# Weight tails from GpSimd to VectorE, the scale row from VectorE to ScalarE, and the integer matmul of each first tile one pair later

**Trace summary.** How to read it: one execution, slowest core, us unless ns; L and a number is a source line. 1 busy time by engine, 2 the same in 40 slices (tenths; PEclk the granted TensorE clock), 3 DMA queues, 4 the chain that set the end, 5 groups by cost and what they waited for, 6 DMA issues and landing times.

```text
span 1613.8 us, 30559 instructions; the slowest of 8 cores (1606.4 to 1613.8 us)
## 1 busy us (share of the span) xinstructions
PE 1504.0 (93%) x9912; PEld 971.3 (60%) x9912; DVE 1271.5 (79%) x1974; ACT 819.6 (51%) x1416; POOL 812.7 (50%) x432
## 2 busy tenths in 40 slices
PE   4576999999999999999999999999999999999965
PEld 3434656666666666666656666666666666656622
DVE  6888777788777778877877788787777877777775
ACT  4435445454554545555545554554555545445445
POOL 5553455545554555564545545554545564554540
PEclk9797999999999999999999999999999999999988
DMA  8234132223313223232132332222223222132221
GB/s 279 92 92 113 53 92 59 86 92 79 86 61 91 81 64 92 79 92 85 61 92 62 83 92 80 86 66 86 84 61 93 79 93 85 60 92 53 66 66 53
DMA packets 107516, 135.67 MB, mean 84 GB/s; under 512 B 79712, under 2 KB 79712, under 8 KB 106976
## 3 DMA queue, kind: packets, MB, share of 16 engines
q1 hardware_dynamic: 107072, 133.72, 28.2%
q10 hardware_dynamic: 288, 0.01, 0.0%
HBM read 81.27 MB, written 33.55 MB: 71 GB/s over the span
## 4 chain that ended last, share of the span: by engine, by line
PE 55%; DVE 17%; ACT 11%; issue 8%; DMA 7%; DVEq 1%; SPq 1%; ACTq 0%; POOL 0%; POOLq 0%
PE psb L449 28%; PE psa L395 17%; PE psc L470 9%; DMA qT<-qb 6%; ACT junk L901 3%; DVE pool L604 3%; DVE pool L658 2%; DVE pool L654 2%; DVE pool L628 2%; DVE stats L636 2%; ACT pool L931 2%; ACT junk L926 2%; ACT stats L895 1%; ACT ah L874 1%; DVE pool L601 1%
## 5 line engine op out<-in xcount | busy, mean ns | idle before, releaser
L314 POOL TENSOR_TENSOR al<-gS,ah 128x512 bf16<-128x512 f32 x160 | 219.3, 1371 | 558.8 <-ACT ah L874 558.2
L470 PE MATMUL psc<-qrs,qT 128*128 128x512 bf16 x1008 | 231.4, 383 | 46.1 <-DMA qT<-qb 31.0
L395 PE MATMUL psa<-xh,wbl 128*128 128x256 bf16 x1984 | 236.8, 273 | 0.0
L395 PE MATMUL psa<-xh,wbh 128*128 128x256 bf16 x1984 | 236.8, 273 | 0.0
L395 PE MATMUL psa<-xl,wbh 128*128 128x256 bf16 x1984 | 236.8, 273 | 0.0
L449 PE MATMUL psb<-wsh,ah 128*128 128x512 bf16 x896 | 231.0, 380 | 5.0 <-DVE pool L601 5.0
L329 POOL TENSOR_TENSOR pool<-pool,bcr 128x1024 f32<-128x1024 f32 x64 | 163.8, 2559 | 139.3 <-DMA pool<-x 129.8
L449 PE MATMUL psb<-wsh,al 128*128 128x512 bf16 x896 | 230.8, 380 | 0.0
L449 PE MATMUL psb<-wsl,ah 128*128 128x512 bf16 x896 | 230.8, 380 | 0.0
L395 PEld LDWEIGHTS psa<-xh,wbh 128*128 128x128 bf16 x1984 | 194.1, 98 | 35.5
L395 PEld LDWEIGHTS psa<-xl,wbh 128*128 128x128 bf16 x1984 | 194.2, 98 | 22.4
(11 more groups left out here) (117 smaller groups left out, 1972.1 us busy)
## 6 DMA issues: line engine op xcount, KB each, us to landing
XT<-xT SPq DMA_DIRECT2D x64, 512.0 KB, 4.4
pool<-x SPq DMA_DIRECT2D x64, 512.0 KB, 3.9
y<-pool SPq DMA_DIRECT2D x64, 512.0 KB, 3.1
pool<-wcT SPq DMA_DIRECT2D x4, 1024.0 KB, 10.4
pool<-wbT SPq DMA_DIRECT2D x3, 1024.0 KB, 14.8
pool<-rhsT SPq DMA_DIRECT2D x6, 512.0 KB, 4.1
pool<-wbT SPq DMA_DIRECT2D x2, 512.0 KB, 8.1
csr<-rhsT SPq DMA_DIRECT2D x2, 512.0 KB, 6.3
```

The lines of the kernel that those rows point to most:

```text
L314: e.tensor_tensor(piece(al, r), PSRC[r], piece(ah, r), OP.subtract).then_inc(g_pl, 1)
L395: ins = e.matmul(ps1[b][:, jo * CT:(jo + 1) * CT], wt[:, kk * D + j * 128: kk * D + (j + 1) * 128], xt[:, kk * CT:(kk + 1) * CT], start=(i ...
L470: ins = e.matmul(ps[h][:], qT[i % 2][:, kk * 128:(kk + 1) * 128], qrs[:, kk * D + h * 512: kk * D + (h + 1) * 512], start=(kk == 0), stop= ...
```

**Old kernel.**

| what | before |
|---|---|
| median of 3 timed runs | 1617.53 us |
| the profiled execution, its own time | 1615.8 us |
| its span on the profiled core | 1613.8 us |
| busy: TensorE / VectorE / ScalarE / GpSimd | 1504.0 / 1271.5 / 819.6 / 812.7 us |
| TensorE busy in 0-160 us | 99.1 us |
| TensorE busy in 160-1540 us | 1365.6 us |
| TensorE busy in 1540-1614 us | 39.2 us |

**Reference program.**

```python
lam = sigmoid(log_lambda_raw)
h = scan(h * lam + (1 - lam) * (x @ Wb.T + bb))      # along the sequence
z = layernorm(h @ Wc.T + bc + x) * gamma + beta      # per row
u = layernorm(x + z)
s_l = max(absmax(u, per row), 1e-12) / 127;  s_r = max(absmax(rhs, per column), 1e-12) / 127
q = clip(round(u / s_l), -127, 127) @ clip(round(rhs / s_r), -127, 127)
y = layernorm(u + q * s_l * s_r)
```

**Patch.** The second parts of the weights that GpSimd made (two quarters of Wb, and the copies and half of the sums of Wc) are made on VectorE, in a new order with the scans of pair 0 earlier; `bias_row` is cut into two halves, and the second one stands behind the first product. The two copies of the rhs scales out of PSUM move from VectorE to ScalarE. `mm3` of the first tile of a pair moves from the end of its pair into the next pair, between the third and the fourth product, with its eviction, its last norm and its store. In the DMA queue, the turn of a first tile no longer stands behind the store of the tile ahead of it. The rows of the last two tiles are loaded into the buffers `XT`, which are free by then, and so earlier; and in the last pair five products stand ahead of `mm3` of tile 60.

```diff
+        def xrow(i):
+            return X[i % 2] if i < NT - 2 else XT[i % 2][:]
...
-                for c in range(NCH):
-                    if c:
-                        store_y(2 * c - 2)
-                    if c + 1 < NCH:
-                        load_x(2 * c + 2)
+                for c in range(NCH - 1):
+                    load_x(2 * c + 2)
...
+                    if c:
+                        store_y(2 * c - 2)
+                    turn_q(2 * c)
+                    if c:
                         store_y(2 * c - 1)
-                    turn_q(2 * c)
-                    if c + 1 < NCH:
-                        load_x(2 * c + 3)
+                    load_x(2 * c + 3)
                     turn_q(2 * c + 1)
+                turn_q(NT - 2)
+                store_y(NT - 4)
+                turn_q(NT - 1)
...
-                    e.tensor_tensor(X[i % 2], X[i % 2], bet[:], OP.add).then_inc(g_xb, 1)
-                x_lo(0)
-                x_lo(1)
-                wb_lo(2)
-                wb_lo(3)
-                x_lo(2)
-                x_lo(3)
-                wc_lo_raw(0)
-                wc_lo_sum(0)
-                for r in range(4):
+                    e.tensor_tensor(xrow(i), xrow(i), bet[:], OP.add).then_inc(g_xb, 1)
+                for m in range(4):
+                    x_lo(m)
+                for r in range(7):
                     g_lo(0, r)
-                wc_lo_raw(1)
-                wc_lo_sum(1)
-                for r in range(4, 7):
-                    g_lo(0, r)
-                for n in range(2, 4):
-                    wc_lo_raw(n)
-                    wc_lo_sum(n)
-                x_rows(0)
-                x_rows(1)
+                x_bc(0)
+                x_bc(1)
+                x_beta(0)
+                x_beta(1)
                 for c in range(NCH - 1):
                     for r in range(3):
                         g_lo(c + 1, r)
...
                         x_lo(2 * c + 5)
                     g_lo(c + 1, 5)
                     g_lo(c + 1, 6)
-                    x_rows(2 * c + 2)
-                    x_rows(2 * c + 3)
+                    for i in (2 * c + 2, 2 * c + 3):
+                        x_bc(i)
+                        x_beta(i)
...
+                def bias_row(h):
+                    idx = 0
+                    for u, m, us in (((qT[0], 2, 2), (qT[1], 0, 4)), ((qT[0], 3, 2), (junk, 1, 6)))[h]:
...
-                bias_row()
-                for c in range(NCH):
-                    if c + 1 < NCH:
-                        mm1(c + 1, 3)
-                    for r in range(5):
+                bias_row(0)
+                for c in range(NCH - 1):
+                    mm1(c + 1, 3)
+                    for r in range(3):
                         prod(c, r)
-                    if 0 < c < NCH - 1:
+                        if c == 0 and r == 0:
+                            bias_row(1)
+                    if c:
+                        mm3(2 * c - 2, 0)
+                        mm3(2 * c - 2, 1)
+                    prod(c, 3)
+                    prod(c, 4)
+                    if c:
                         mm3(2 * c - 1, 0)
                         mm3(2 * c - 1, 1)
                     prod(c, 5)
...
                         if c == 0:
                             scale_row()
                         mm1(c + 2, 2)
-                    if c == NCH - 1:
-                        mm3(2 * c - 1, 0)
-                        mm3(2 * c - 1, 1)
-                    mm3(2 * c, 0, ps3 if c < NCH - 1 else ps1)
-                    mm3(2 * c, 1, ps3 if c < NCH - 1 else ps1)
+                for r in range(5):
+                    prod(NCH - 1, r)
+                mm3(NT - 4, 0)
+                mm3(NT - 4, 1)
+                prod(NCH - 1, 5)
+                prod(NCH - 1, 6)
+                mm3(NT - 3, 0)
+                mm3(NT - 3, 1)
+                mm3(NT - 2, 0, ps1)
+                mm3(NT - 2, 1, ps1)
                 mm3(NT - 1, 0)
                 mm3(NT - 1, 1)
...
-                def wc_lo(n):
-                    e.wait_ge(a_ch, 3 * n + 2)
+                def wc_lo_raw(n):
+                    e.wait_ge(a_cr, 2 * n + 2)
                     e.scalar_tensor_tensor(wcomb(wsl, 2, n), ST[n][:, 0:512], omc[:, n:n + 1], wcomb(wsh, 2, n),
-                                           OP.mult, OP.subtract).then_inc(v_cl, 1)
-                    e.wait_ge(a_ch, 3 * n + 3)
+                                           OP.mult, OP.subtract).then_inc(v_cr, 1)
+                    e.tensor_tensor(wcombs(wsl, 0, 2, n), ST[n][:, D:2 * D].rearrange("p (m f) -> p m f", m=2),
+                                    wcombs(wsh, 0, 2, n), OP.subtract).then_inc(v_cr, 1)
+                def wc_lo_sum(n):
+                    e.wait_ge(a_cs, n + 1)
                     e.wait_ge(v_T, 4 * n + 4)
-                    e.tensor_tensor(wcombs(wsl, 5, 7, n), WT[n % 2][:, 1024:2048].rearrange("p (m f) -> p m f", m=2),
-                                    wcombs(wsh, 5, 7, n), OP.subtract).then_inc(v_cl, 1)
+                    e.tensor_tensor(wcombs(wsl, 3, 7, n), WT[n % 2].rearrange("p (m f) -> p m f", m=4),
+                                    wcombs(wsh, 3, 7, n), OP.subtract).then_inc(v_cs2, 1)
...
+                w_lo(2)
                 e.wait_ge(v_om, 6)
                 e.wait_ge(v_id, 1)
+                e.wait_ge(v_set, 11)
+                scan(0)
+                w_lo(3)
+                scan(1)
+                wc_sums(0)
+                scan(2)
+                scan(3)
+                carry(0)
+                sum1(0)
+                sum2(0)
                 for n, (u, dst) in enumerate(((bbc[:, 0:4], qT[0]), (bbc[:, 4:8], qT[1]), (u12, junk))):
                     ub = u.unsqueeze(2).broadcast_to([128, 4, 128])
                     e.tensor_copy(blocks(dst[:, 0:512]), ub).then_inc(v_bb, 1)
                     e.wait_ge(v_bb, 2 * n + 1)
                     e.tensor_tensor(blocks(dst[:, 512:1024]), ub, blocks(dst[:, 0:512]), OP.subtract).then_inc(v_bb, 1)
-                e.wait_ge(v_set, 11)
-                scan(0)
-                scan(1)
-                scan(2)
-                wc_sums(0)
-                scan(3)
-                carry(0)
-                sum1(0)
-                wc_lo(0)
-                sum2(0)
+                wc_lo_raw(0)
                 wc_sums(1)
                 sum4(0)
-                wc_lo(1)
+                wc_lo_raw(1)
+                wc_lo_sum(0)
                 scan(4)
                 wc_sums(2)
+                wc_lo_raw(2)
+                wc_lo_sum(1)
+                wc_sums(3)
+                wc_lo_raw(3)
                 scan(5)
-                wc_lo(2)
-                wc_sums(3)
-                wc_lo(3)
+                wc_lo_sum(2)
+                wc_lo_sum(3)
                 rhs_max(0)
+                bc_add(0)
                 scan(6)
+                bc_add(1)
                 rhs_max(1)
-                for h in range(2):
-                    e.wait_ge(p_bc, h + 1)
-                    if h == 0:
-                        e.wait_ge(ld_bc, 16)
-                    e.tensor_tensor(bcr[:, h * 512:(h + 1) * 512], ps3[h][:],
-                                    bcr[:, h * 512:(h + 1) * 512], OP.add).then_inc(v_bc, 1)
                 scan(7)
                 carry(1)
...
-                e.wait_ge(p_cs, 1)
-                e.wait_ge(a_rq, 6)
-                for h in range(2):
-                    e.tensor_copy(csr[:, h * 512:(h + 1) * 512], ps3[h][:]).then_inc(v_csr, 1)
                 scan(10)
-                mm3_evac(0)
                 for c in range(1, NCH - 1):
                     a, b = 2 * c, 2 * c + 1
                     scan(4 * c + 7)
...
                     sum2(c + 1)
                     evac(c, 1)
                     evac(c, 2)
+                    mm3_evac(a - 2)
                     evac(c, 3)
                     sum4(c + 1)
                     evac(c, 4)
...
                     evac(c, 6)
                     absmax(a)
                     evac(c, 7)
+                    if c + 2 == NCH:
+                        break
                     norm1_t(b)
                     q_round(a)
                     norm1_r(b)
-                    if c + 2 < NCH:
-                        scan(4 * c + 8)
+                    scan(4 * c + 8)
                     absmax(b)
-                    if c + 2 < NCH:
-                        scan(4 * c + 9)
+                    scan(4 * c + 9)
                     q_round(b)
-                    if c + 2 < NCH:
-                        scan(4 * c + 10)
-                    mm3_evac(a)
-                for n in range(5):
-                    evac(NCH - 1, n)
+                    scan(4 * c + 10)
+                evac(NCH - 1, 0)
+                norm1_t(NT - 3)
+                q_round(NT - 4)
+                evac(NCH - 1, 1)
+                norm1_r(NT - 3)
+                evac(NCH - 1, 2)
+                evac(NCH - 1, 3)
+                absmax(NT - 3)
```

(150 more changed lines are left out.)

**Effect.** Faster: a run takes 1.7% less time than it did.

The change took the kernel from 1616.79 to 1588.81 us (medians): the ratio is 0.9833, with a 95% interval of 0.9814 to 0.9853, so 28 us or 1.7% faster. The profiled core's span fell from 1613.8 to 1587.0 us.

What follows compares the result with a forecast made beforehand. TensorE was taken to bound the kernel, busy 593.28 of 600 us in the steady stretch, with gains mainly in head and tail. Terms of 10 + 11 + 9 + 2 = 32 us gave 1586 us, between 1571 and 1605.

Steps and rivals of the forecast that it cites:

- Head, the matmul: Head: of TensorE's 13.9 us wait for the rhs scales ahead of the first integer matmul, 10 us go by reordering.
- products that are ready stand in their place: Head and tail: ready products fill TensorE's waits of 13.9 and 15.3 us, by order alone, for 10 and 11 us.
- the limit put on it: Head: only 10 of the 13.9 us count, since VectorE must still finish a scan before the next quarter.
- Head, the weights: Head: earlier scans and a bias row waiting for one weight piece at a time gain 9 of 25.2 us of waits.
- VectorE has some 11 us more to do: Weight stage: twelve pieces of 1024 elements add 17 us at 1.4 us each; the four it had lose 6 us.
- Steady stretch: Steady stretch: TensorE has about 1% to give there, and the change gains 2 us.
- most of its waits for turned rows go, and the other limits stay: Steady stretch: TensorE loses most waits for turned rows while other limits remain, giving 2 us.
- Tail: Tail: 11 of the 15.3 us wait for the last pairs' turned rows go; the last tiles' norms remain one chain.
- The way to the other side: Head: VectorE's operations stay at 2.9 us, twelve pieces add some 35 us, gains are eaten; about 1622 us.

**Why the time was forecast right, and three terms of the sum were not.**

The forecast was 1586 us, between 1571 and 1605, and 1588.81 us came. Its sum of 32 us was near the measured 28, but by terms that cancelled: 10 + 9 for the head, 2 for the steady stretch, 11 for the tail, against 17.0, 15.9 and -6.2 on the profiled cores. That the total came out is luck.

**The main cause.** The change moved the integer matmul of each first tile to a place where its turned rows are always there. In the steady stretch that took the time per pair from 46.64 to 46.09 us, 15.9 us over 29 pairs, and TensorE is busy 600 of 600 us. In the head, with the old weight stage put back beside it, the changed kernel still came to the last quarter of pair 2's first matmuls (`mm1`, the products with Wb) 11.4 us earlier than before, net of the one integer matmul it then owed. That is 27 us, and the weights add 6; the new tail takes 6 back.

**Head, the matmul (forecast 10 of a wait of 13.9 us): right**, 11.4 us. The step "products that are ready stand in their place" held, and so did the limit put on it: TensorE now waits 5.2 us there for VectorE's scan. The scale copies went to ScalarE in the same run, and no run separates the two. The trace of the kernel before speaks for the matmul: the scan that the next quarter needs ended there at 149.9 us, so that without the matmul in the way the quarter could have begun near 150 us instead of 164.2, which, less the 3.45 us of the matmul then owed, is 10.8 of the 11.4 us (an estimate).

**Head, the weights (forecast 9 us): right in kind, a little too large.** With the old stage put back the kernel took 1596.2 us, about 6 us more by the ratios, and the last quarter of pair 2's `mm1` started 5.6 us later (7.4 by the medians of the eight cores). The step "VectorE has some 11 us more to do" was wrong in sign: VectorE took on twelve pieces of 1024 elements, which cost some 7 us more than the four that it had alone (from VectorE's lines in 20-110 us), and was still busy 121.95 us instead of 126.85 in the first 160 us, since operations that were not in the sum ran shorter too (below). The gain was not larger because the products of pair 0 started 18.6 us earlier (82.9 against 101.6 us, with half the bias still to do) and then met VectorE's chain of rhs scales and norms, which ended 6 us earlier only.

**Steady stretch (forecast 2 us): far too small.** The term was mis-sized at the step "most of its waits for turned rows go, and the other limits stay": the waits went, no other limit showed, and they were worth 15.9 us and not 2. The rows had it: 593.28 of 600 us busy is 6.7 us in 600, or 15 us in all, and 13.2 of the 31.0 us of waits for turned rows lie there (the other 17.8 in the tail). All of it went. I took a share of 1% for small and did not multiply it by 1350 us. The cause of the wait was in the chain of waits before: the DMA queue's turn of a first tile stood behind the store of the tile ahead of it. Turning ahead of the store in the kernel before, with nothing else changed, gave 1599.6 us and took 10.4 us off the steady stretch of the slowest core, 14.0 by the medians of the eight. Putting the store first again in the changed kernel gave 1591.0 us and left the steady stretch as it was. So either remedy removes most of these waits, and the later matmul removes them on every core.

**Tail (forecast 11 us): wrong in sign**, 6.2 us lost. The failed step is "products that are ready stand in their place", for the 15.3 us in the tail. TensorE no longer waited 15.3 us for turned rows, but 11.3 us in one piece for an eviction, because VectorE's new order put each half of tile 61's norm behind an eviction that waits for one of GpSimd's sums of the last rows. The second of these sums waits for the load of its rows, the load stands in the DMA queue behind the store of tile 59, and that store waits for tile 59's last norm, which stands in ScalarE's list behind the first half of tile 61's. Putting tile 61's norm first took the kernel to 1579.2 us. Even so the tail of the slowest core was only 1.6 us shorter than before (4.5 by the medians of the eight). On the profiled cores it took, from the last quarter of the last pair's `mm1` to tile 61's integer matmul, 65.5 us before, 69.2 after and 63.6 with the norm first, and the last two hold one integer matmul more (3.45 us), the one that was moved; from there to the end it took 31.5, 37.4 and 35.3 us. So with the norm first the products came 5.3 us earlier (some 8 us on cores 1, 3, 5 and 7), and 4 to 6 us were given back behind them. ScalarE shows most of that, after:

```profile
1563.61 1.04 ACT L939 ACTIVATE junk<-pool 128x1024 bf16<-128x1024 f32 x1
...
1565.95 1.24 ACT L944 ACTIVATE pool<-pool,stats 128x1024 f32<-128x1024 f32 x1
1567.10 1.23 ACT L935 ACTIVATE pool<-pool,small,stats 128x1024 f32<-128x1024 f32 x1
```

The third norm of tile 61 (3.5 us) now stands ahead of the last tile's scaling, which the end waits for; before, it stood behind it. And the last integer matmul took 5.44 us where it took 3.61 before. This second half is read from the traces, and no run isolated it. The wait of 15.3 us was one in which VectorE and ScalarE worked on tiles 60 and 61: filling TensorE's gap with products did not remove that work.

**The way to the other side**, VectorE's operations staying at 2.9 us: they fell to 1.2 us per 1024 elements.

**What to carry to other kernels.**

A small share of idle time in a steady loop is worth its share times the whole loop: here 0.55 us per pair were 15.9 us, more than any one gap in the head. When an engine waits for a transfer, look at what stands ahead of its issue in the same queue and what that waits for; two swapped lines gave 16 us here. A long wait of the busiest engine in a tail can be filled for nothing only where no other engine is working through its own list in that time: follow the last tiles through every engine's list before filling it. Where the slowest core sets the time, read a gain on all cores: the two swapped lines were worth 10 us of the steady stretch on one core and 14 on the median one.

**What the runs showed of the hardware.**

VectorE's operations lasted far longer beside GpSimd's than I had allowed for. Before, VectorE's timeline and GpSimd's at the same time:

```profile
22.07 3.99 DVE L694 TENSOR_SCALAR small<-small 128x8 f32<-128x8 f32 x1
...
27.64 4.32 DVE L702 CAST qT<-small 128x512 bf16<-128x512 f32 x1
```

```profile
21.97 4.07 POOL L300 TENSOR_TENSOR wbl<-pool,wbh 128x2048 bf16<-128x2048 f32 x1 [5.24 <-ACT wbh L844]
27.61 4.07 POOL L300 TENSOR_TENSOR wbl<-pool,wbh 128x2048 bf16<-128x2048 f32 x1 [1.57 <-ACT wbh L844]
```

After, with GpSimd out of that stage, operations of the same lines and shapes:

```profile
21.76 0.17 DVE L700 TENSOR_SCALAR small<-small 128x8 f32<-128x8 f32 x1
...
47.04 0.42 DVE L719 CAST junk<-small 128x512 bf16<-128x512 f32 x1
```

An operation on 8 columns took 3.99 us instead of 0.17, and a cast of 512 took 4.32 us instead of 0.42: each began just behind a GpSimd operation and lasted to about its end, whatever its own size. With the old weight stage put back in the changed kernel it returned: a cast of the same shape took 4.30 us, and an operation on 4 columns, begun 0.2 us behind GpSimd's 4.07 us, took 3.85. So work of 0.2 us on VectorE cost 4 us here, and VectorE's busy time counts it. Of the fall of that busy time from 1271.5 to 1190.5 us most lies in the steady stretch, though (479.13 to 454.14 us in the window of 600), where the weights play no part, and no run isolates its cause. The Trainium skill, "SBUF — State Buffer", section "Who interferes with whom", says that casts and tensor-scalar operations can, in some modes, take a pair of ports that GpSimd shares, that operations with two SBUF inputs contend with GpSimd's reads, and that whoever issues first has the pair for the whole instruction while the other is blocked; these rows agree.

TensorE's granted clock was 1.00 through the middle of every run, and the two gaps below cost more than their length. Windows of the run after, behind the wait of 5.2 us ahead of the last quarter of pair 2's first matmuls:

```profile
143.80:147.00 3.20, 3.20 (x16) 2.28 (x17) 1.22 (x1) 1.35 (x2) 1.37 (x1) 0.50 0.34 128
147.00:150.00 3.00, 3.00 (x18) 2.22 (x17) 2.73 (x5) 2.20 (x3) 2.86 (x2) 0.59 0.00 0
150.00:160.00 10.00, 10.00 (x57) 5.33 (x56) 8.00 (x12) 3.38 (x5) 3.18 (x3) 1.00 0.14 26
```

Having stood still for 5.2 us, TensorE worked at 0.50, the lower of its two levels (1.2 GHz), and was back at 1.00 by 150 us. Its first 32 matmuls there took 6.3 us, from 143.75 to 150.02, where 32 take 3.5 us at the full clock. The last integer matmul, after another wait of 5.4 us, took 5.44 us at 0.59 where the kernel before, after a wait of 2.5 us, took 3.61 us at 1.00.
